# A decoder layer: semaphore clears behind the first head loads, routed gathers four ahead in a dead buffer, the first gate weights in three parts

### Which function is being tuned?

```python
x = x + _L0_attn_ref(_layernorm(x, axis=-1), ...)               # 16 heads of 128, softmax
x = x + _L0_xattn_ref(_layernorm(x, axis=-1), ctx, ctx, ...)    # 4 retention heads of 128
x = x + _L0_ffn_ref(_layernorm(x, axis=-1), ...)                # 16 experts, top 4, one shared expert

# the last block, h: 2048 x 512
probs = softmax(h @ router_w.T)
top_vals, top_idx = top_k(probs, 4); top_vals /= sum(top_vals)
routed = sum over the 4 chosen e of top_val * (silu(h @ w_gate[e]) * (h @ w_up[e])) @ w_down[e]
shared = silu(h @ sh_gate) * (h @ sh_up) @ sh_down
return routed + sigmoid(h @ sh_gate_w) * shared
```

### What does the change do?

Three edits, in three stages.

The clears of spent semaphores become two ranges, one of a single number and one of 24 in a row, and move behind the loads of the first head and of all turned tokens.

The gathered tiles go into `rows`, seen as four tiles of four results (`GOTS` is 4). Each of the four places has a semaphore of its own for landing. GpSimd no longer waits for a landing; from tile 4 on it waits until tile t-4 has been added. The steps in which VectorE adds tiles are now written out one by one, since a tile's place must be a constant.

The gate weights of step 0 are loaded, split and waited for in three parts of 128 columns. The first part goes ahead of the token load, the other two behind it.

```diff
-        return s.numbers
+        return [range(number, number + 1) for number in s.numbers]
...
-        return s.numbers[-24:]
+        late = s.numbers[-24:]
+        assert late == list(range(late[0], late[0] + len(late)))
+        return [range(late[0], late[-1] + 1)]
...
-                for number in spent:
-                    sp.sem_clear(range(number, number + 1))
                 load_head(0, True)
                 for h in range(1, RH):
                     load_turned(h, rest_in)
+                for numbers in spent:
+                    sp.sem_clear(numbers)
                 with sp.Fori(1, RH) as h:
                     load_head(h, False)
...
-        got = s.sb("got", [P, 2, TOPK, E])
+        GOTS = NT // TOPK
+        got = rows[:, :, :].rearrange("p (g k) e -> p g k e", k=TOPK)
...
-        fetched = s.sem("fetched")
+        fetched = [s.sem(f"fetched{g}") for g in range(GOTS)]
...
-            load_w(0, 0, None, w_gate, g_raw, g_loaded, g_ready)
+            def load_gate_part(it, loaded):
+                cols = slice(it * P, (it + 1) * P)
+                sp.dma_start(g_raw[:, :, cols], w_gate[1][0, :, :, cols]).then_inc(loaded, 16)
+
+            load_gate_part(0, g_part_loaded[0])
             load_x(0, 0, None)
+            load_gate_part(1, g_part_loaded[1])
+            load_gate_part(2, g_loaded)
             load_w(0, 0, None, w_up, u_raw, u_loaded, u_ready)
...
             for t in range(NT):
-                if t > 0:
-                    pool.wait_ge(fetched, 16 * TOPK * t)
-                if t > 1:
-                    pool.wait_ge(gathered, SEED + TOPK * (t - 1))
+                if t >= GOTS:
+                    pool.wait_ge(gathered, SEED + TOPK * (t - GOTS + 1))
                 for k in range(TOPK):
                     nc.gpsimd.indirect_dma_start(
-                        out=got[:, t % 2, k, :], out_offset=None, in_=slot_out,
-                        in_offset=bass.IndirectOffsetOnAxis(ap=slot[:, t, k:k + 1], axis=0)).then_inc(fetched, 16)
+                        out=got[:, t % GOTS, k, :], out_offset=None, in_=slot_out,
+                        in_offset=bass.IndirectOffsetOnAxis(ap=slot[:, t, k:k + 1], axis=0)).then_inc(
+                        fetched[t % GOTS], 16)
...
-                pe.wait_ge(w_ready, load_index(n, this) + 1)
+                if not isinstance(n, int) or n > 0 or w is not g_w:
+                    pe.wait_ge(w_ready, load_index(n, this) + 1)
...
+                        if isinstance(n, int) and n == 0 and w is g_w:
+                            if it < IT - 1:
+                                pe.wait_ge(g_part_ready, it + 1)
+                            else:
+                                pe.wait_ge(g_ready, 1)
...
-            weights_high(0, 0, g_loaded, g_raw, g_w, gate_done, g_hi)
+            for it in range(IT):
+                cols = slice(it * P, (it + 1) * P)
+                act.wait_ge(g_loaded if it == IT - 1 else g_part_loaded[it], 16)
+                nc.scalar.activation(g_w[:, HI, :, cols], g_raw[:, :, cols], ACT.Copy).then_inc(
+                    g_hi if it == IT - 1 else g_part_hi, 1)
...
-                dve.wait_ge(fetched, t * (16 * TOPK) + 16 * TOPK)
+                dve.wait_ge(fetched[t % GOTS], (t // GOTS + 1) * (16 * TOPK))
...
-                        rows_of, got[:, bass.ds(t % 2, 1), j, :].rearrange("p a e -> p (a e)"),
+                        rows_of, got[:, t % GOTS, j, :],
...
-            weights_low(0, 0, g_raw, g_w, g_hi, g_ready)
+            for it in range(IT):
+                cols = slice(it * P, (it + 1) * P)
+                if it < IT - 1:
+                    dve.wait_ge(g_part_hi, it + 1)
+                else:
+                    dve.wait_ge(g_hi, 1)
+                nc.vector.tensor_tensor(g_w[:, LO, :, cols], g_raw[:, :, cols], g_w[:, HI, :, cols],
+                                        ALU.subtract).then_inc(g_ready if it == IT - 1 else g_part_ready, 1)
...
-                return (before, before + 1) if n in doubles else (before,)
+                return n, ((before, before + 1) if n in doubles else (before,))
```

More of the change, by code:

```diff
@@ L1820, in experts @@
         g_loaded = s.sem("g_loaded")
+        g_part_loaded = [s.sem(f"g_part_loaded{it}") for it in range(IT - 1)]
+        g_part_hi = s.sem("g_part_hi")
+        g_part_ready = s.sem("g_part_ready")
         u_loaded = s.sem("u_loaded")
@@ L2443, in step @@
                     dve.wait_ge(down_read, n - 1)
-                    for tile in own:
+                    for tile in own[1]:
                         add_routed(n - C0 + tile)
-                    dve.wait_ge(gathered, TOPK * (n - C0) + (TOPK * (own[-1] + 1) + SEED))
+                    dve.wait_ge(gathered, TOPK * (n - C0) + (TOPK * (own[1][-1] + 1) + SEED))
                 if before not in (None, *ROUTES):
```

### Where does the old version spend its time?

The page is one execution under the profiler, slowest core; times in us unless marked ns, Lnnn a source line. Parts: engine busy times, 40 slices in busy tenths (PEclk is TensorE's granted clock), DMA queues, the critical chain, the costliest instruction groups (busy, mean ns, idle before and its releaser), DMA issues. The chain is left out here.

```text
span 2319.5 us, 38646 instructions
## 1 busy us (share of the span) xinstructions
PE 2174.7 (94%) x13202; PEld 1918.6 (83%) x13202; DVE 1401.1 (60%) x2563; ACT 983.0 (42%) x2062; POOL 466.1 (20%) x458
## 2 busy tenths in 40 slices
PE   6999999999999999998677979999999999999987
PEld 4888888887888888887566759999999999999986
DVE  5666665556655666666576745426666666665555
ACT  3444444445444444444342231215666666664110
POOL 1222232222222232232004300720000000000333
PEclk8999999999999999999898989999999999999998
DMA  5233322222222211211514542856888888887566
GB/s 223 98 106 100 104 97 73 72 72 86 96 72 72 86 41 55 72 54 45 184 48 126 156 150 89 324 188 196 262 288 275 271 278 277 277 266 264 181 214 208
DMA packets 187297, 356.42 MB, mean 154 GB/s; under 512 B 9824, under 2 KB 119008, under 8 KB 177376
## 3 DMA queue, kind: packets, MB, share of 16 engines
q1 hardware_dynamic: 176992, 322.01, 42.2%
q0 software_dynamic: 10240, 33.56, 4.2%
HBM read 255.92 MB, written 91.23 MB: 150 GB/s over the span
## 5 line engine op out<-in xcount | busy, mean ns | idle before, releaser
L80 PE MATMUL attn_bank<-weights_w,weights_xt 128*128 128x512 f32 x768 | 310.2, 404 | 14.0 <-DVE attn_qk L674 5.1
L81 PE MATMUL attn_bank<-weights_w,weights_xt 128*128 128x512 f32 x768 | 304.1, 396 | 0.0
L82 PE MATMUL attn_bank<-weights_w,weights_xt 128*128 128x512 f32 x768 | 303.3, 395 | 0.0
L902 POOL TENSOR_TENSOR attn_rms<-attn_sums,all_neg_half 128x4 f32<-128x4 f32 x128 | 135.8, 1061 | 746.8 <-DVE attn_sums L670 746.8
L560 ACT ACTIVATE attn_probs<-attn_bank,attn_neg_max 128x256 f32<-128x256 f32 x256 | 119.3, 471 | 300.3 <-DVE attn_neg_max L693 300.3
L80 PE MATMUL moe_gate<-moe_hT,moe_g_w 128*128 (+1 forms) x736 | 208.1, 283 | 10.1 <-DVE moe_g_w L2246 10.1
L80 PE MATMUL moe_up<-moe_hT,moe_u_w 128*128 (+1 forms) x736 | 210.2, 286 | 0.0
L2064 POOL DMA_INDIRECT moe_got<-slot_out,moe_slot x64 | 67.6, 1057 | 704.5 <-DMA slot_out<-moe_y 609.6
L82 PE MATMUL moe_gate<-moe_hT,moe_g_w 128*128 (+1 forms) x736 | 208.4, 283 | 0.0
L81 PE MATMUL moe_gate<-moe_hT,moe_g_w 128*128 (+1 forms) x736 | 208.2, 283 | 0.0
L82 PE MATMUL moe_up<-moe_hT,moe_u_w 128*128 (+1 forms) x736 | 207.5, 282 | 0.0
(11 more groups left out here) (327 smaller groups left out, 5703.1 us busy)
## 6 DMA issues: line engine op xcount, KB each, us to landing
moe_d_raw<-in_w_down SPq DMA_DIRECT2D x48, 768.0 KB, 5.4
moe_g_raw<-in_w_gate SPq DMA_DIRECT2D x48, 704.0 KB, 4.8
moe_u_raw<-in_w_up SPq DMA_DIRECT2D x48, 704.0 KB, 4.6
moe_hT<-xt_scratch SPq DMA_DIRECT2D x32, 1024.0 KB, 5.7
weights_xt<-xt_scratch SPq DMA_DIRECT2D x31, 1024.0 KB, 6.5
slot_rows<-attn_zeros SPq DMA_DIRECT2D x24, 1024.0 KB, 8.6
moe_x_rows<-slot_rows SPq DMA_DIRECT2D x32, 512.0 KB, 5.2
slot_out<-moe_y SPq DMA_DIRECT2D x32, 512.0 KB, 6.6
```

Of the source, the lines that this page charges most:

```text
L80: nc.tensor.matmul(out, a_hi, b_lo, start=start, stop=False)
L81: nc.tensor.matmul(out, a_lo, b_hi, start=False, stop=False)
L82: return nc.tensor.matmul(out, a_hi, b_hi, start=False, stop=stop)
L902: nc.gpsimd.tensor_tensor(rms[:, n, :], sums[:, n, :], neg_half[:, 0:HG], ALU.pow).then_inc(rms_ready, 1)
```

### How long did it take before?

| | |
|---|---|
| device time, three runs | 2320.21, 2323.32, 2329.63 us (median 2323.32) |
| profiled execution | 2321.41 us |
| its span | 2319.5 us |
| mean granted clock of TensorE, share of full | 0.981 |
| TensorE busy | 2174.7 us, 94% of the span |
| VectorE busy | 1401.1 us, 60% |
| ScalarE busy | 983.0 us, 42% |
| GpSimd busy | 466.1 us, 20% |
| moved by DMA | 356.42 MB, 154 GB/s on average |

### What happened to the run time?

Run time went down by 0.8%.

The changed kernel takes 2307.4 us, median of five runs (2304.55 to 2308.77); the kernel before took 2323.3 beside it (five runs, 2320.21 to 2329.63). The ratio is 0.992, with a 95% interval of 0.990 to 0.994: faster by 0.8%. The profiled execution took 2305.04 us, its span 2303.3, mean granted clock 0.982; the one before took 2321.41. The two profiles are 16.4 us apart.

The account below looks back on a forecast made before the run. TensorE was taken as busy nearly everywhere, so only its idle places pay. Gains of 13.7 (end), 1.35 (clears) and 1.0 (gate parts) make 16.05 us: 2305.4 from the profiled 2321.4, 2307.3 from the median, stated as 2306, range 2301 to 2314.

Parts of the forecast that it names:

- The ring: Kernel's end: gathers four tiles ahead remove VectorE's tile waits; steps 72 to 79 shrink from 73.60 to 60.87, gaining 12.73 us.
- The last step: Kernel's end: last down projection starts 5.9 us after its products began, not 6.87, gaining 0.97.
- The last projection's clock: Last down projection on TensorE: half clock expected after about 3.4 us idle; no gain counted, 2.4 us more if higher.
- the two small terms: Retention-stage semaphore clears, 1.35 us, and experts' gate weights in three parts, 1.0 us; together 2.35.
- The clears: Retention stage start: 25 clears become two behind later loads, head loads 1.35 us earlier; bounds 0 to 1.35, taken 1.35.
- The waits behind are all on work that moves along: Retention stage: reason given for taking the clears' full 1.35 us as carried onward.
- The three parts: Experts' start: gate weights loaded in thirds let the up projection begin 1.0 us earlier; bounds gain 2.0, loss 0.9.
- Late tokens: Rival, last steps: token loads exceed their 11.25 us cover, one us a step for seven steps, 2313; chance 0.14.
- Crowding: Rival, last steps: up to sixteen queued gathers delay token loads, 2329 at a third of the engines; chance 0.05.
- Only a sign: Rival, kernel's end: VectorE's order sets the pace, gathers' wait only a sign, end gains nothing, 2319; chance 0.05.
- Parts paying one by one: Rival, experts' start: each gate part pays its own start, up projection 3.6 us late, 2310; chance 0.08.
- The sum: Whole kernel: 13.7 + 1.35 + 1.0 = 16.05 us gained, forecast 2306.

Follow-up runs that it names:

- e1: Kernel before with only the gather edits (gathers four tiles ahead, additions at fixed addresses), old clears and gate load: ratio 0.9932 to before.
- e5: Whole change, but room for two gathered tiles instead of four, still without the landing wait: ratio 0.9937 to before.
- e6: Whole change with four tiles of room, but each tile's gathers again wait until the tile before has landed: ratio 0.9942 to before.
- e4: Whole change run again, unchanged, on the same chip as its three parts: ratio 0.9919 to before.
- e9: Whole change plus VectorE's reordered last step and two-tile steps one earlier, but the 25 single clears put back: ratio 0.9934 to before.
- e8: Whole change, but first gate weights in two parts, a third ahead of the tokens, two thirds behind: one run, first load to last addition 933.92 us.

### Why was the prediction right, and where it was not?

- **The ring.** Right in mechanism and size. Forecast stretch 60.87, measured 61.15; e1 shows it alone, e5 and e6 that its two causes each carry most of it.
- **The last step.** 5.9 forecast, 5.81 measured.
- **The last projection's clock.** This step failed in kind. The forecast took the nearest row (half clock behind 4.23 us) and counted nothing, with 2.4 as a bound. The profile of the change showed the 2.4; e4 and e5 showed half clock behind the same 3.16. With equal idle it goes either way, so the fair price was a share of 2.4. In that profile it stood in for the two small terms, which hardly show there; that the sum came out there is in part luck.
- **The clears.** 1.35 forecast, 1.40 in the mean at the first key product and 1.2 at the experts' start with the half-clock stretches taken off. "The waits behind are all on work that moves along" thus holds, as far as twelve profiles show it. What the forecast counted at nothing is the clock of this stage, which differs by up to 5 us between profiles (half of 17.8 to 28.4). In the changed kernel's own pair it takes back 0.9 (half of 19.6 less 17.8) of some 1.05, which leaves the 0.16.
- **The three parts.** 1.0 forecast; *products* is 18.53 in three profiles with one load and 17.91 in the mean of eight with three parts (17.66 to 18.55): 0.6. The term was too large, and the step behind it is the length of the gate product, taken over from before as 6.26 us: from its start to the up projection's it took 6.99 to 7.98. With one load the clock rose 12.03 to 12.24 us behind the issue of the first load, with three parts 11.55 to 12.11, so the 1.2 to 1.8 us by which the product started earlier were spent at half clock: 24 to 28 of its 36 matmuls instead of 19 to 21 (in the changed kernel up to 1379.5). In six of the eight profiles TensorE then went into the up projection without idle time. The up weights landed 0.96 to 1.84 us later than before, where 1.0 was forecast; in the changed kernel their split ended at 1381.07, with the gate product, and in e5, the latest, TensorE waited 0.45 us for it.
- **The rivals.** Late tokens: no wait of TensorE for tokens in the last steps, landing 8.4 at worst. Crowding: the same row. Only a sign: e1. Parts paying one by one: the Trainium skill (DMA: Bandwidth & Descriptors, Anatomy of one DMA) fits about 2.0 us of fixed cost for each transfer on GpSimd's path; taken over to the sync engine's transfers and paid in a row, that would be an estimated 4 for two more. The up weights' 0.96 to 1.84 disagree: the starts overlap.
- **The sum.** 1.2 and 0.6 instead of 1.35 and 1.0, 13.5 for the ring and the last step, and 0 to 2.4 by the clock of the last projection make 15.3 to 17.7 where 16.05 was forecast. The profiled pair showed 16.4 by another mix, with the last products at 2289.77 and not 2287.4.

### What carries over to other kernels?

Where an engine that issues gathers waits both for a landing and for the reader, look at the ring as a whole: dropping the landing wait with room for two, or room for four with the wait, each gave most of the gain here, since the reader's pace, 8.5 us a step, was only a little faster than the ring's 9.8 us a tile. A microsecond gained at a stage's start is to be followed to the next stage, and TensorE's half-clock stretches are to be taken off on both sides before it is called lost. A term that hangs on TensorE's clock behind some 3 us of idle (2.62 and 3.16 here) is a chance and not a number. When the time of a run scatters more than the effect, measure distances between two rows inside each profile, from a row that the change can't move.

### What did the runs show of the hardware?

- The granted clock behind an idle time of TensorE, last down projection of twelve profiles: 2.10 us, the higher level in 3 of 3; 3.16 us, the higher level throughout in 2 of 5, half in the others, two of which rose before the projection ended; 4.23 to 6.56 us, half at the first matmul in 4 of 4. Behind the 2.62 us of the retention stage shown under e9 it was half in 4 of 12. The Trainium skill (TensorE: Matmul & The Clock Gate, Part 1) says that the gate's own cycle runs freely and does not start with the kernel, so that one kernel's slow matmuls vary by run; the five cases at 3.16 us and the twelve at 2.62 us agree.
- VectorE's first row of the retention stage, ahead of which no part of the change or of an experiment has an edit, stood at 1111.49 to 1116.84 us: 5.4 us of scatter that no kernel made.
- At the experts' start the sync engine took 0.60 to 0.72 us to issue a transfer (1367.74 to 1371.05, five transfers), where before it took 0.35 and twice 0.42. With two parts it was 0.57 to 0.62 (e8), so it isn't the number of parts alone; the cause was not tried.
